# Two-convolution block on eight cores: shared sums move to the result's place, and half a spilled image moves into the freed work space

## The chip, the cores and the metric

The kernel runs on the 8 cores of one Trainium2 chip. Every core runs the same program on its own inputs, and there is no exchange between cores. The metric is the device time of the slowest core in microseconds (us).

## What is computed

```
xq = round(x / max|x| * 127) / 127 * max|x|          (x: 32 x 128 x 56 x 56, float32)
y1 = conv3x3(xq, quantized w1)                       (128 to 128 channels, padding 1)
z  = relu(batch_norm(y1, gamma1, beta1))             (statistics over all images and pixels)
zq = round(z / max|z| * 127) / 127 * max|z|
y2 = conv3x3(zq, quantized w2)
out = relu(batch_norm(y2, gamma2, beta2) + x)
```

The quantization range of x, the batch statistics and the range of z each need all 32 images before the next step can begin. So the work falls into stages with hard borders.

## The kernel before, in words

Each core computes the first convolution for all 128 channels of all 32 images, and the second one for its own 16 output channels. One image is 128 partitions x 3136 float32 numbers (1568 KB). `ring` in SBUF holds 15 images (slots 0 to 14) and a sixteenth place, slot 15 (`SLOTS` in the code), which is a work space in the first convolution.

- **Stage A** (to about 164 us): SP loads all images one after another, and DVE finds the largest absolute value (lines 700 and 737).
- **Stage B** (about 164 to 469 us): the first convolution. An image is cut into 4 chunks, so there are 128 chunks, counted by g. For each chunk PE computes sums that two output rows share (weights `SHARED_ROW`, lines 468 and 470, from `u`, which DVE adds up at line 755), then sums that two output columns share (lines 499 and, in a "nested" chunk, 505, from `v12` and `v12_odd`, which POOL adds up at lines 390 and 398), and then each output's own sums (lines 517, 468, 470). The row sums lie in one PSUM bank and the column sums in the next. ACT copies both kinds to `shared` (line 607: 3 pieces of 196 numbers, or 4 in a nested chunk); POOL adds column sums to row sums in `shared` (line 409); DVE adds the own sums from PSUM, writes the chunk to its place in `ring`, and keeps the maximum (`combine`, line 779); DVE then takes the chunk's statistics (`count`, line 786). Between the copies of its first two chunks in an image ACT quantizes the next image (`quantize`, line 584). 61 of the 128 chunks are nested: the first and third of each image from the second image on, but for the very last.
- Stage B overwrites an image's slot with its result y1. 17 of the 32 results don't fit and are written to DRAM (`y1_d`, `y_spill` in the profile), as the slots are needed for further images. These transfers are done by about 356 us.
- **Border B to C** (about 469 to 475 us): statistics on DVE. SP loads the first of the 17 spilled images into slot 15 in three parts, as the work space comes free (lines 351, 355 and 357), and part of x for the end (line 353).
- **Stage C** (about 475 to 565 us): ACT and DVE turn y1 into quantized z (lines 629 and 881), PE convolves it (line 551), DVE takes y2 out (lines 870, 874). SP loads the other 16 spilled images (lines 363, 365, 369) and this core's x (line 374), each as soon as both engines have read the image that lay in the slot.
- **Stage D** (to the end): statistics of y2, the sum with x (DVE, line 911), relu (ACT, line 638), and the stores of 6.4 MB (SP, line 379).

Every engine works through a fixed list in program order. Semaphores order the engines: `shared_done` (PE has both kinds of shared sums), `shared_out` (ACT has copied them), `summed` (POOL has added), `own_done` (PE), `combined` (DVE), `first_ready` (DVE has quantized a third of the first image). PE may write the shared banks of chunk g when `shared_out` has reached g - 1. SP's queue carries all large transfers and is served in order of issue.

## Time and profile before

| | before |
|---|---|
| median of 3 runs (596.0 to 596.84) | 596.8 us |
| the profiled execution's own time | 594.81 us |
| its span, slowest core (2) | 593.0 us |
| spans of the eight cores | 589.3 to 593.0 us |
| busy: PE, DVE, ACT, POOL | 67%, 86%, 45%, 48% of the span |
| moved by DMA | 148.33 MB |

The span is the time from the first to the last instruction of a core; the execution's own time is 1.8 us more. "Busy" of PE counts pipelined matmuls with modelled ends. The word "issue" in a chain means that an engine waited for nothing that the profile shows. A buffer's name in a row is that of the whole tensor: `ring` stands for images and work space alike, `w_t` for `w2_t`, `u` for all that is kept in that room.

### The profile page before, as it was taken

The page shows a single profiled execution, that of the slowest core. Times are in us where ns is not written, and L with a number is a line of the kernel's source. Part 1 is how long each engine was busy: PE and PEld are TensorE (multiplying, and loading weights), DVE is VectorE, ACT ScalarE, POOL GpSimd, SP SyncE. Part 2 cuts the span into 40 slices and gives each one's busy share as a digit, 9 for nine tenths or more (in the row PEclk, how much of TensorE's full clock was granted, in tenths as well). Part 3 has the DMA queues.
Part 4 walks back from the last instruction along what each step waited for, and adds up shares of the span by engine and source line. Part 5 has one row for each costly group of instructions (what it writes and reads, how often), then busy time and mean ns, then how long its engine had stood idle before and what let it go on. Part 6 is the DMA issues. An engine that isn't in the chain of part 4 may idle for free.

```text
span 593.0 us, 10756 instructions; the slowest of 8 cores (589.3 to 593.0 us)
## 1 busy us (share of the span) xinstructions
PE 396.9 (67%) x4314; PEld 303.2 (51%) x4314; DVE 509.9 (86%) x836; ACT 269.6 (45%) x254; POOL 286.5 (48%) x268
## 2 busy tenths in 40 slices
PE   0000000000699999999999999999999997887610
PEld 0000000000367877888787778878777675565400
DVE  1189998677989999999999999999999986786484
ACT  0000000000056666575666657566665485676455
POOL 4000000000069999999999999999999500000000
PEclk9999999999999999999999999999999999999965
DMA  8999999999705999999999980000000399999988
GB/s 246 333 341 344 343 340 347 342 339 334 250 15 197 279 312 336 315 349 320 348 322 333 327 281 2 1 2 1 1 2 2 75 317 338 338 341 341 337 323 292
DMA packets 18481, 148.33 MB, mean 250 GB/s; under 512 B 2176, under 2 KB 3712, under 8 KB 8064
## 3 DMA queue, kind: packets, MB, share of 16 engines
q1 hardware_dynamic: 17568, 146.26, 73.8%
q10 hardware_dynamic: 864, 1.39, 0.9%
q8 instruction: 34, 0.56, 0.4%
q14 instruction: 15, 0.12, 0.1%
HBM read 113.92 MB, written 33.72 MB: 249 GB/s over the span
## 4 chain that ended last, share of the span: by engine, by line
DVE 53%; DMA 22%; issue 12%; PE 8%; ACT 3%; SPq 0%; POOL 0%; ACTq 0%; DVEq 0%
DVE ring L786 17%; DVE ring L779 15%; DMA ring<-x 11%; DVE ring L700 9%; DMA ring<-y_spill 7%; PE psum L551 6%; DVE u L755 6%; DMA ring<-gamma_rows 4%; ACT ring L638 2%; DVE by_image L800 1%; PE psum L450 1%; ACT q L629 1%; DVE by_image L779 1%; DVE taps_and_x L911 1%; DVE q L766 0%
## 5 line engine op out<-in xcount | busy, mean ns | idle before, releaser
L409 POOL TENSOR_TENSOR ring<-ring 128x392 f32<-128x392 f32 (+1 forms) x128 | 188.2, 1471 | 24.4 <-ACT ring L607 15.7
L584 ACT ACTIVATE q<-ring,numbers 128x1680 uint16<-128x1680 f32 (+1 forms) x62 | 105.5, 1702 | 119.4 <-DVE numbers L743 119.4
L517 PE MATMUL psum<-q,taps_and_x 128*128 128x196 f16 x1512 | 153.6, 249 | 0.1
L607 ACT COPY ring<-psum 128x588 f32<-128x588 f32 (+1 forms) x128 | 92.7, 724 | 111.3 <-PE psum L505 66.8
L390 POOL TENSOR_TENSOR ring<-q 128x420 f16<-128x420 f16 (+1 forms) x65 | 59.8, 920 | 159.5 <-DVE q L766 159.5
L517 PEld LDWEIGHTS psum<-q,taps_and_x 128*128 128x128 f16 x1512 | 132.9, 96 | 0.3 <-DVE by_image L779 0.3
L786 DVE BATCH_NORM_STATS2 ring<-ring 128x6 f32<-128x392 f32 x252 | 129.2, 551 | 0.1
L779 DVE CUSTOM_DVE_ANT_0 ring<-psum,ring 128x784 f32<-128x784 f32 x128 | 122.4, 956 | 2.0 <-POOL ring L409 1.9
L700 DVE TENSOR_REDUCE ring<-ring 128x1 f32<-128x3136 f32 x29 | 97.8, 3414 | 14.5 <-DMA ring<-x 14.5
L450 PE MATMUL psum<-w_t 128*128 128x384 f16 x92 | 18.9, 349 | 110.2 <-DVE ring L737 109.6
L470 PE MATMUL psum<-u,taps_and_x 128*128 128x392 f16 x256 | 86.2, 337 | 0.2 <-DVE u L755 0.2
L551 PE MATMUL psum<-q,w_t 128*32 128x392 f16 x1536 | 72.5, 342 | 16.5 <-issue 13.1
L470 PE MATMUL psum<-q,taps_and_x 128*128 128x392 f16 x268 | 79.7, 338 | 0.0
L629 ACT ACTIVATE q<-ring,numbers 128x1568 uint16<-128x1568 f32 x32 | 57.9, 1813 | 33.0 <-PE psum L551 23.9
L551 PEld LDWEIGHTS psum<-q,w_t 128*32 128x32 f16 x1536 | 52.7, 96 | 36.3 <-issue 24.1
L450 PEld LDWEIGHTS psum<-w_t 128*128 128x128 f16 x92 | 8.6, 103 | 119.9 <-issue 110.5
L755 DVE TENSOR_TENSOR u<-q 128x812 f16<-128x812 f16 (+1 forms) x65 | 63.7, 980 | 0.1
L881 DVE TENSOR_SCALAR q<-ring,numbers 128x1568 uint16<-128x1568 f32 x32 | 35.1, 1100 | 25.1 <-PE psum L551 17.0
L468 PE MATMUL psum<-q,taps_and_x 128*128 128x392 f16 x134 | 45.3, 338 | 0.0
L468 PE MATMUL psum<-u,taps_and_x 128*128 128x392 f16 x128 | 43.1, 337 | 0.0
L499 PE MATMUL psum<-ring,taps_and_x 128*128 128x196 f16 x256 | 42.2, 246 | 0.0
L499 PEld LDWEIGHTS psum<-ring,taps_and_x 128*128 128x128 f16 x256 | 24.5, 96 | 21.5
(104 smaller groups left out, 284.2 us busy)
## 6 DMA issues: line engine op xcount, KB each, us to landing
ring<-x SPq DMA_DIRECT2D x46, 1568.0 KB, 35.8
y_spill<-ring SPq DMA_DIRECT2D x17, 1568.0 KB, 15.0
ring<-y_spill SPq DMA_DIRECT2D x15, 1568.0 KB, 26.2
ring<-x SPq DMA_DIRECT2D x12, 392.0 KB, 25.7
ring<-x_own SPq DMA_DIRECT2D x3, 1568.0 KB, 41.0
out<-ring SPq DMA_DIRECT2D x12, 392.0 KB, 4.8
ring<-y_spill SPq DMA_DIRECT2D x2, 784.0 KB, 9.0
ring<-w ACTq DMA_DIRECT2D x2, 576.0 KB, 20.8
```

Source lines behind the costliest of these rows:

```text
L409: nc.gpsimd.tensor_tensor(here[:, 0:2 * rows].rearrange("p (r k) n -> p r k n", k=2), here[:, 2:4].rearrange("p (r k) n -> p r k n", r=1). ...
L468: return pe.matmul(out, weights, crossed, start=start, stop=stop)
L470: return pe.matmul(out, weights, both, start=start, stop=stop)
L499: mm = pe.matmul(shared_psum[:, g % 2, 2], w1_t[:, 5 * k + 1, :], v12[:, half, at + k:at + k + CP, :], start=(k == 0), stop=(k == 1))
L517: mm = pe.matmul(bank, w1_t[:, ODD_ROW * row + 5 * k + weight, :], rows(c, row + 2 * k)[:, :, AT_COL[at_col]:AT_COL[at_col] + W2], start=( ...
L551: mm = pe.matmul(psum[32 * row:32 * row + 32, r % Y2_BANKS, 0:N2], w2_t[:, ky, dx, :, :].rearrange("p k o -> p (k o)"), q[:, r % 2, first: ...
L584: nc.scalar.activation(pixels(p, lo, hi), pixels_in(p, lo, hi), ACT.Identity, bias=v("raised"), scale=v("x_steps")).then_inc(q_ready, 1)
L607: nc.scalar.copy(shared[:, g % 2, 2:2 + parts], shared_psum[:, g % 2, 0:parts]).then_inc(shared_out, 1)
L700: nc.vector.tensor_reduce(x_max[:, a:a + 1], ring[:, a % SLOTS, :], AX.X, ALU.max, apply_absolute_value=True).then_inc(range_found, 1)
L755: nc.vector.tensor_tensor(u[:, h, lo:hi, :], q[:, p % 2, first + 2 * lo:first + 2 * hi - 1:2, :], q[:, p % 2, first + 1 + 2 * lo:first + 2 ...
L779: nc.vector.tensor_tensor_reduce(y1_chunk(g), own_psum[:, g % 2], shared[:, g % 2, 0:4], 1.0, LOWEST, ALU.add, ALU.max, tops[:, g:g + 1]). ...
L786: op = nc.vector.bn_stats(stats[:, p % 2, 2 * c + e, :], y1_chunk(g)[:, 2 * e:2 * e + 2, :])
```

## The change

`shared` (2352 numbers in each partition) is gone. ACT now makes two copies for each chunk. The first takes the row sums straight to the chunk's own place in `ring` (the last two of its four pieces), as soon as PE signals them with the new semaphore `rows_done`; in the first image it waits until the whole image has been quantized, since it overwrites its slot. The second takes the column sums to a small buffer `cols` (784 numbers). POOL adds from there to the chunk's place, and DVE's `combine` reads its second operand from the same place that it writes. The work space shrinks from 3133 numbers to 1565, and numbers 1565 to 3135 of the slot's 3136 are loaded from the spilled image already in stage B; at the border only 1565 are left. The raw weights of the second convolution, which pass through the slot in stage A, are put in another place of it.

```diff
-        shared = small(2 * 6 * CN2).rearrange("p (g k n) -> p g k n", g=2, k=6)
+        cols = small(2 * 2 * CN2).rearrange("p (g r n) -> p g r n", g=2, r=2)
...
+        UNUSED = used[0]
...
+            sp.dma_start(ring[:, SLOTS, UNUSED:HW], y1_d[:, place_at(SLOTS), UNUSED:HW]).then_inc(x_loaded[SLOTS], 16)
             sp.dma_start(x_held, x_own[:, TAPS * P // 2:(XE - 1) * N2]).then_inc(early_loaded, 16)
...
-            sp.wait_ge(combined, B * CH - 1)
-            sp.dma_start(ring[:, SLOTS, 0:6 * CN2], y1_d[:, place_at(SLOTS), 0:6 * CN2]).then_inc(x_loaded[SLOTS], 16)
             sp.wait_ge(own_done, B * CH)
             sp.dma_start(x_early, x_own[:, 0:TAPS * P // 2]).then_inc(early_loaded, 16)
             sp.wait_ge(combined, B * CH)
-            sp.dma_start(ring[:, SLOTS, 6 * CN2:KEPT], y1_d[:, place_at(SLOTS), 6 * CN2:KEPT]).then_inc(x_loaded[SLOTS], 16)
+            sp.dma_start(ring[:, SLOTS, 0:KEPT], y1_d[:, place_at(SLOTS), 0:KEPT]).then_inc(x_loaded[SLOTS], 16)
             sp.wait_ge(aggregated, B)
-            sp.dma_start(ring[:, SLOTS, KEPT:HW], y1_d[:, place_at(SLOTS), KEPT:HW]).then_inc(x_loaded[SLOTS], 16)
+            sp.dma_start(ring[:, SLOTS, KEPT:UNUSED], y1_d[:, place_at(SLOTS), KEPT:UNUSED]).then_inc(x_loaded[SLOTS], 16)
...
-                here = shared[:, g % 2]
+                here = y1_chunk(g)
                 rows = 2 if (p, c) in NESTED else 1
                 nc.gpsimd.tensor_tensor(here[:, 0:2 * rows].rearrange("p (r k) n -> p r k n", k=2),
                                         here[:, 2:4].rearrange("p (r k) n -> p r k n", r=1).broadcast_to([P, rows, 2, CN2]),
-                                        here[:, 4:4 + rows].rearrange("p (r k) n -> p r k n", k=1).broadcast_to([P, rows, 2, CN2]),
+                                        cols[:, g % 2, 0:rows].rearrange("p (r k) n -> p r k n", k=1).broadcast_to([P, rows, 2, CN2]),
                                         ALU.add).then_inc(summed, 1)
...
+                    mm.then_inc(rows_done, 1)
...
+                    act.wait_ge(rows_done, g + 1)
+                    if p == 0:
+                        act.wait_ge(first_ready, len(FIRST))
+                    nc.scalar.copy(y1_chunk(g)[:, 2:4], shared_psum[:, g % 2, 0:2])
                     act.wait_ge(shared_done, g + 1)
                     if g >= 2:
                         act.wait_ge(combined, g - 1)
-                    parts = 4 if (p, c) in NESTED else 3
-                    nc.scalar.copy(shared[:, g % 2, 2:2 + parts], shared_psum[:, g % 2, 0:parts]).then_inc(shared_out, 1)
+                    rows = 2 if (p, c) in NESTED else 1
+                    nc.scalar.copy(cols[:, g % 2, 0:rows], shared_psum[:, g % 2, 2:2 + rows]).then_inc(shared_out, 1)
...
-                nc.vector.tensor_tensor_reduce(y1_chunk(g), own_psum[:, g % 2], shared[:, g % 2, 0:4],
+                nc.vector.tensor_tensor_reduce(y1_chunk(g), own_psum[:, g % 2], y1_chunk(g),
                                                1.0, LOWEST, ALU.add, ALU.max, tops[:, g:g + 1]).then_inc(combined, 1)
```

ACT's list at the start of stage B, before the change (the copies of the first four chunks, with the second half of the next image quantized after the first, and a nested chunk):

```order
L584 ACTIVATE q<-ring,numbers 128x60x28 [waits rate_ready,cleared]
L607 COPY ring<-psum 128x588 [waits shared_done]
L584 ACTIVATE q<-ring,numbers 128x52x28
L607 COPY ring<-psum 128x588 [waits shared_done]
L607 COPY ring<-psum 128x588 [waits combined,shared_done] x2
L607 COPY ring<-psum 128x784 [waits combined,shared_done]
```

and the same chunks with the change:

```order
L591 ACTIVATE q<-ring,numbers 128x60x28 [waits rate_ready,cleared]
L613 COPY ring<-psum 128x2x196 [waits first_ready,rows_done]
L618 COPY ring<-psum 128x196 [waits shared_done]
L591 ACTIVATE q<-ring,numbers 128x52x28
L613 COPY ring<-psum 128x2x196 [waits first_ready,rows_done]
L618 COPY ring<-psum 128x196 [waits shared_done]
L613 COPY ring<-psum 128x2x196 [waits first_ready,rows_done]
L618 COPY ring<-psum 128x196 [waits combined,shared_done]
L613 COPY ring<-psum 128x2x196 [waits first_ready,rows_done]
L618 COPY ring<-psum 128x196 [waits combined,shared_done]
L613 COPY ring<-psum 128x2x196 [waits rows_done]
L618 COPY ring<-psum 128x392 [waits combined,shared_done]
```

Each copy has become two with a wait each, and in the first image the first of them also waits for `first_ready`, ahead of the quantization.

SP's list from the last image load of stage B to the first loads of stage C, before the change:

```order
L337 DMA ring<-x 128x3136 [waits aggregated,stored3]
L345 DMA taps_and_x<-x_own 128x880
L347 DMA u<-diagonal 128x128 [waits shared_done]
L348 DMA u<-same_channel 128x152
L349 DMA u<-x_own 128x392
L351 DMA ring<-y_spill 128x1176 [waits combined]
L353 DMA taps_and_x<-x_own 128x1472 [waits own_done]
L355 DMA ring<-y_spill 128x1820 [waits combined]
L357 DMA ring<-y_spill 128x140 [waits aggregated]
L363 DMA ring<-y_spill 128x1568 [waits odd_rows_read]
```

and with the change:

```order
L344 DMA ring<-x 128x3136 [waits aggregated,stored3]
L352 DMA ring<-y_spill 128x1571
L353 DMA taps_and_x<-x_own 128x880
L355 DMA u<-diagonal 128x128 [waits shared_done]
L356 DMA u<-same_channel 128x152
L357 DMA u<-x_own 128x392
L359 DMA taps_and_x<-x_own 128x1472 [waits own_done]
L361 DMA ring<-y_spill 128x1428 [waits combined]
L363 DMA ring<-y_spill 128x137 [waits aggregated]
L369 DMA ring<-y_spill 128x1568 [waits odd_rows_read]
```

1571 numbers of each partition have moved ahead of the wait for `shared_done`, and the transfer that stood ahead of the wait for `own_done` (1176 numbers) is gone. The lists of PE, POOL and DVE keep their order.

## Rows read from the trace of the kernel before

**Rows 1.** Cores: span and mean granted TensorE clock.
```profile
core 1: 591.9 us, clock 0.975
core 2: 593.0 us, clock 0.979
```

**Rows 2.** Windows: busy PE, PEld, DVE, ACT, POOL, each (x instructions); clock; DMA share, GB/s.
```profile
420.00:440.00 20.00, 20.00 (x177) 15.69 (x176) 20.00 (x40) 12.16 (x13) 18.61 (x18) 1.00 0.01 2
...
468.00:478.00 10.00, 8.88 (x74) 4.63 (x76) 7.92 (x23) 5.01 (x7) 2.90 (x9) 1.00 0.90 216
```

**Rows 3.** Waits from 180 to 460 us: POOL's; there are none of PE or DVE.
```profile
POOL ring L409 <- ACT ring L607: 10.8, 30, 0.4
```

**Rows 4.** Groups of instructions from 180 to 460 us, shapes apart.
```profile
L786 DVE BATCH_NORM_STATS2 ring<-ring 128x6 f32<-128x392 f32 x238 | 122.0, 551 | 0.0
L779 DVE CUSTOM_DVE_ANT_0 ring<-psum,ring 128x784 f32<-128x784 f32 x119 | 113.7, 955 | 0.0
...
L755 DVE TENSOR_TENSOR u<-q 128x812 f16<-128x812 f16 x59 | 58.3, 988 | 0.0
...
L607 ACT COPY ring<-psum 128x784 f32<-128x784 f32 x60 | 48.8, 813 | 64.8 <-PE psum L505 64.8
...
L607 ACT COPY ring<-psum 128x588 f32<-128x588 f32 x59 | 38.0, 643 | 38.7 <-PE psum L499 38.7
```

**Rows 5.** Timeline of PE in one image: row sums, column sums, own sums.
```profile
411.61 0.33 PE L470 MATMUL psum<-u,taps_and_x 128*128 128x392 f16 x1
411.78 0.34 PE L468 MATMUL psum<-u,taps_and_x 128*128 128x392 f16 x1
...
412.47 1.57 PE L517 MATMUL psum<-q,taps_and_x 128*128 128x196 f16 x16
413.88 0.33 PE L470 MATMUL psum<-u,taps_and_x 128*128 128x392 f16 x1
```

**Rows 6.** Timelines of ACT, POOL and DVE in the same image.
```profile
412.67 0.81 ACT L607 COPY ring<-psum 128x784 f32<-128x784 f32 x1 [1.97 <-PE psum L505]
...
413.56 1.86 POOL L409 TENSOR_TENSOR ring<-ring 128x784 f32<-128x784 f32 x1
...
414.72 1.14 DVE L755 TENSOR_TENSOR u<-q 128x812 f16<-128x812 f16 x1
...
419.73 0.85 DVE L755 TENSOR_TENSOR u<-q 128x812 f16<-128x812 f16 x1
```

**Rows 7.** Timeline at the start of stage B.
```profile
166.25 1.25 DVE L766 TENSOR_SCALAR q<-ring,numbers 128x1456 uint16<-128x1456 f32 x1
...
166.65 1.60 ACT L584 ACTIVATE q<-ring,numbers 128x1456 uint16<-128x1456 f32 x1
...
167.57 1.32 POOL L390 TENSOR_TENSOR ring<-q 128x420 f16<-128x420 f16 x1 [0.86 <-DVE q L766]
...
170.98 0.97 DVE L779 CUSTOM_DVE_ANT_0 ring<-psum,ring 128x784 f32<-128x784 f32 x1
```

**Rows 8.** Timeline of SP's queue at the border from stage B to C.
```profile
468.27 0.43 SPq L351 DMA_DIRECT2D ring<-y_spill  x1
468.74 0.43 SPq L353 DMA_DIRECT2D taps_and_x<-x_own  x1
...
475.79 0.32 SPq L363 DMA_DIRECT2D ring<-y_spill  x1
476.50 0.37 SPq L365 DMA_DIRECT2D ring<-y_spill  x1
```

**Rows 9.** Issue to landing, from the answers on lines 363 and 365.
```profile
DMA to landing us min/median/max: 8.2/8.2/8.2
...
DMA to landing us min/median/max: 9.8/9.8/9.8
```

**Rows 10.** Chain that ended last, in stage C.
```profile
520.45 40.47 DMA ring<-y_spill
```

**Rows 11.** Timeline of DVE on core 1: its last image in stage C.
```profile
559.02 1.10 DVE L881 TENSOR_SCALAR q<-ring,numbers 128x1568 uint16<-128x1568 f32 x1 [3.04 <-PE psum L551]
```

More of the change, by code:

```diff
@@ L170, in build_program @@
         g21, g01 = (early[:, (10 + 3 * k) * P:(13 + 3 * k) * P] for k in range(2))
-        w2_raw = ring[:, SLOTS, 6 * CN2:6 * CN2 + 9 * P]
+        w2_raw = ring[:, SLOTS, UNUSED:UNUSED + 9 * P]
         w_own = early[:, 16 * P:16 * P + 9 * OC].rearrange("p (t o) -> p t o", t=9)
@@ L241, in build_program @@
         u_ready = sem("u_ready")
+        rows_done = sem("rows_done")
         shared_done = sem("shared_done")
@@ L300, in z_rows_of, with y1_chunk @@
             return z_rows(r).bitcast(U16)[:, :, 1:1 + W].rearrange("p (i e) (k b) -> p e k i b", e=2, k=2)[:, e]
+        def y1_chunk(g):
+            p, c = divmod(g, CH)
+            return ring[:, slot_b(p), :].rearrange("p (x c n) -> p x c n", x=4, c=CH)[:, :, c, :]
         def halves_before(p):
@@ L491, in _ @@
                     for kx in range(3):
-                        taps_of(shared_psum[:, g % 2, 0:2], w1_t[:, SHARED_ROW + kx, :],
-                                u[:, half, at:at + CP, :], kx, kx == 0, kx == 2)
+                        mm = taps_of(shared_psum[:, g % 2, 0:2], w1_t[:, SHARED_ROW + kx, :],
+                                     u[:, half, at:at + CP, :], kx, kx == 0, kx == 2)
+                    mm.then_inc(rows_done, 1)
                     if p == 0 and c < len(FIRST):
@@ L769, in round_first @@
                 add_rows(0, *FIRST_PAIRS[k])
-            def y1_chunk(g):
-                p, c = divmod(g, CH)
-                return ring[:, slot_b(p), :].rearrange("p (x c n) -> p x c n", x=4, c=CH)[:, :, c, :]
             def combine(g):
```

## Prediction, made before the changed kernel was run

> **What bounds the kernel now.** I read the spans of the cores first. The slowest is core 2 with 593.0 us, core 1 follows 1.1 us behind it [rows 1]. The profiled execution took 594.81 us, 1.8 us more than its span; the median of the runs is 596.8, 2.0 us above that. I sum against the profiled execution and carry the difference over to the median. A measurement of this kernel tells about 0.2% (1.2 us) from no change.
>
> Then I read windows, the waits in them and the groups behind them. In stage B both PE and DVE are busy in all of 20 us, and POOL in 18.61 of 20 [rows 2]. From 180 to 460 us neither PE nor DVE waits for anybody; POOL waits 10.8 us for ACT in 280 us [rows 3]. Which of the two full engines sets the pace? Two things in the timeline say PE. First, its starts are evenly spaced: row-sum matmuls of 392 columns follow each other after 0.17 us, and the 16 column matmuls from 412.47 to 413.88 us after 0.088 us each [rows 5]. An image has 24 of the first kind and 60 of the second: 24 x 0.174 + 60 x 0.088 = 9.45 us, and the images do come every 9.45 us (302 us for 32). So PE has no gap to fill. Second, DVE's full time is elastic. `u<-q` (line 755) takes 0.85 us at 419.73, but 1.14 us at 414.72, where POOL's nested addition runs until 415.42, and it ends 0.44 us after POOL does [rows 6]. DVE is held up 0.28 us in each image by POOL, and POOL's addition begins 0.08 us after ACT's copy ends, which began when PE had its column sums. DVE's own work is thus nearer 9.17 us an image, and it is tied to PE's phase through ACT and POOL.
>
> A rule stands against this reading. The Trainium skill (Perfetto Trace Analysis, Identifying the Most-Contended Engine) takes the engine with the highest occupancy as the bottleneck, and judges PE by its weight loads, not by its matmul time. By that rule DVE (20.00 of 20) would bound stage B and PE (15.69 of 20) would not; I keep it as rival 1.
>
> In stage C the chain follows one transfer of a spilled image for 40.47 us from 520.45 [rows 10]: one of 1568 KB that moves in 4.6 us at the rate below had to queue for most of that. The queue is already backed up at the start: the 784 KB of line 363, issued at 475.79, land after 8.2 us, those of line 365, issued at 476.50, after 9.8 us [rows 8, 9], so 2.3 us apart, or 339 KB/us. From then on the transfers run without a pause until the last image has landed.
>
> **The change, part by part.**
>
> *Two copies for one on ACT.* The copies of 588 and 784 numbers take 643 and 813 ns [rows 4], so 0.17 us for 196 numbers and 0.13 fixed: 392 numbers cost 0.47 us, 196 cost 0.30. A plain chunk goes from 0.64 to 0.77 us, a nested one from 0.81 to 0.94: 0.13 x 4 = 0.5 us an image on an engine that is busy 12.16 of 20 us [rows 2], so 0 on the path. What counts is the end of the second copy. In a nested chunk it is now the copy of 392 numbers alone after PE's last column sum, as the row sums were copied while PE still worked: `shared_out` comes 0.34 us earlier. After a quantization, where ACT arrives late, it comes some 0.2 us earlier, since the nested copy ahead got shorter too. So POOL's waits stay or shrink, its nested addition starts 0.1 to 0.3 us earlier, and DVE's stall of 0.28 us an image mostly goes. PE's pace hides this: it has no wait to lose, so 0 us. What is late next is PE itself; DVE and POOL will show short waits for PE and ACT instead. If instead the copies were slower than I think, ACT has 7 us of 20 as cover.
>
> *The place of the sums.* ACT, POOL and DVE now work in four pieces of 196 numbers instead of one piece. No row has this for ACT or POOL. For DVE the nearest are line 786, which reads two such pieces in 551 ns for 392 numbers (1.41 ns each), and line 779, which reads one piece, writes four and needs 955 for 784 (1.22 each) [rows 4]. From these, pieces cost nothing to 0.19 x 392 = 75 ns; a gain has no source. I take 0, since line 779 is the same instruction and already writes the pieces. At 75 ns, four an image are 0.30 us, just the stall that goes, so 0 to 1 us in all. POOL has 1.39 us in 20 free, 0.66 an image [rows 2].
>
> *The start of stage B.* ACT's first copy must now wait for DVE's last rounding, which ends at 167.50, instead of 166.10; the quantization behind it on ACT, at 166.65 with 1.60 us [rows 7], starts at about 168.35 and ends at 169.95; the second chunk's copies end at 170.6, POOL's addition at 171.65, and DVE's second `combine` starts at 171.8 instead of 170.98 [rows 7]: 0.8 us late. The first chunk is not late: POOL isn't done with `v12` before 168.89 anyway [rows 7]. Behind that `combine` on DVE stand the statistics, `u` of the next image, and the third `combine`. PE writes a chunk's own sums once the `combine` two chunks before is done, and a chunk takes it 9.45 / 4 = 2.4 us, so 0.8 us fit into its lead. DVE then wins back up to 0.28 us an image. So 0 on PE's path, and 0.8 us if DVE sets the pace.
>
> *The end of stage B.* DVE arrives at the last two chunks with its stall gone and then waits for PE's own sums: up to 0.2 us earlier. This moves the start of stage C, but there the transfers decide: 0 for core 2.
>
> *The half image.* 785 KB are loaded after the last image load of stage B, when the queue stands empty until 468 us (DMA share 0.01, [rows 2]): 0 there. At the border 1568 KB become 783. 785 KB at 339 KB/us are 2.3 us. From below: the first transfer of the border goes, issued at 468.27, and the next is issued at 468.74 [rows 8], so the stream starts up to 0.47 us later. From above: the whole border moved only 216 KB/us [rows 2], at which 785 KB are 3.6 us. I take 2.3 - 0.47 = 1.8 us, because the backlog that is left (8.2 us of landing less 2.3) still leaves line 363 no free queue, so nothing of it is lost to an idle gap.
>
> *What arrives at the end.* The last landing, stage C's end and stage D move 1.8 us forward on core 2. Core 1 is different: its last image waited 3.04 us for PE, not for a transfer [rows 11]. If it gains only the 0.2 us, it ends at 591.7 and becomes the slowest; if all move, the slowest ends at 591.2. I take 1.6 us: 593.0 to 591.4.
>
> **Sum:** 594.8 - 1.6 = 593.2 for the execution like the profiled one, and 596.8 - 1.6 = **595.2 us** for the median.
>
> **Rivals.**
>
> 1. *DVE sets the pace of stage B* (12%). For it: no idle time on DVE. Against it: PE's even spacing and the stretched line 755. Then the 0.8 us of the start stay, and with no stall given back: 596.8 - 1.6 + 0.8 = 596.0. If the stall is given back and PE is not the limit, up to 0.28 x 31 = 8.7 us would be won: 586.5; only 2% of the 12, since PE's spacing leaves no room.
> 2. *The transfer was hidden anyway* (12%): stage C is paced by PE on all cores, as on core 1, and a transfer that lands early only lengthens the wait. Gain 0.2 to 0.5 us: 596.4. Against it: the long chain through one transfer.
> 3. *Pieces cost more than the stall gives* (8%), the case on the slower side. Work space and images lie in the same memory, but `combine` now reads the very numbers it writes, in pieces. It decides from 70 ns a `combine` (the 0.28 us stall over four). At 120 ns DVE needs 9.17 + 0.48 = 9.65 us an image, 0.20 above PE's 9.45: 31 x 0.20 = 6.2 us lost, 1.6 won, 601.4.
> 4. *The border gives more* (8%): the removed bytes ran at the border's slow rate and nothing is lost at the start: 3.6 us, 593.2.
>
> That the load does not go early is ruled out by SP's list: it stands ahead of the wait for `shared_done`.
>
> **Numbers.** The forecast holds 60%, with 594.4 to 596.0 as its own spread, since runs of one kernel lie 0.8 us apart. The range of 8 in 10 takes in rival 4 and most of rivals 1 and 2: 593.3 to 597.0. Faster by over 0.2% (under 595.6): three quarters of the forecast (0.45), rival 4 (0.08), the 0.02 of rival 1, and a tail of the others (0.02), so 0.57. Slower by over 0.2%: rival 3 and a little of rival 1, 0.10. Within: 0.33.
>
> **What the changed profile would show.** If right: in stage B line 755 near 0.86 us on the mean instead of 0.99, short waits of DVE for PE or POOL, images still every 9.45 us, stage B's end no later; `combine` within 10 ns of 955; the transfer of line 363 landing after about 6.4 us instead of 8.2; the last image's wait in stage C still for a transfer on core 2, and its start near 559. Wrong if the pitch of the images changes, if `combine` or POOL's addition get longer, or if the last images on the slowest core wait for PE.

## The result, and the profile after

Two samples, each with its own runs of the kernel before on the same chip:

| sample | this | before | this / before [95%] |
|---|---|---|---|
| changed, first | 595.62 us (21 runs) | 596.31 us (21 runs) | 0.9984 [0.9978, 0.9991] |
| changed, second | 598.87 us (11 runs) | 599.96 us (21 runs) | 0.9979 [0.9968, 0.9989] |

0.9984 of 596.3 us is a gain of 0.95 us, with an interval of 0.5 to 1.3 us; the second sample gives 0.7 to 1.9 us. The forecast was a gain of 1.6 us. The ratio compares fast runs alone and is not the quotient of the two medians, which would give 0.7 and 1.1 us. The profiled execution of the changed kernel took 596.1 us and spans 594.3 us; that of the kernel before took 594.8 us, less than any of its 21 runs here (595.28 to 597.02). So the two spans must not be subtracted. Stage A, which the change does not touch but for the place of the second convolution's raw weights, ended at 165.4 us on the mean of the cores in the one and at 163.9 in the other, which is as large as the difference of the spans. I compare from stage to stage instead. Stage A ends here where DVE begins to quantize the first image, and stage B where it begins the last `combine`.

The cores of the changed kernel (span and clock), which answer to [rows 1]:

```profile
core 1: 593.5 us, clock 0.977
core 2: 593.3 us, clock 0.977
core 3: 594.3 us, clock 0.977
```

Core 3 is the slowest now, and cores 1 and 2 lie within 1 us of it.

The chain that ended last, from the page (shares of the span by engine), and under it the head of the same chain inside stage B alone:

```profile
PE 58%; DMA 22%; DVE 14%; ACT 3%; issue 2%; SPq 0%; POOL 0%; ACTq 0%; DVEq 0%
```
```profile
by line: PE psum L524 44.5%; PE psum L476 29.9%; PE psum L474 15.0%; PE psum L506 7.1%; PE psum L512 3.5%
```

In stage B the chain runs through PE and through nothing else. In the kernel before, the same view ran through DVE and none of PE (core 2; the other seven cores look alike in both kernels):

```profile
by line: DVE ring L786 32.7%; DVE ring L779 30.7%; issue 21.0%; DVE u L755 11.5%; DVE by_image L800 2.9%; DVE by_image L779 1.1%; DVE ring L795 0.2%; DVEq L761 0.2%; DVE numbers L748 0.0%; DVE ring L796 0.0%; DVE numbers L751 0.0%; DVE numb
```

With both engines busy all the time, such a chain stays on the one at which it enters the stage, and does not tell which sets the pace: from PE's first matmul of stage B to the end of its last one, 303.47 us pass in both kernels, to 0.01 us on every core. What changed is the end: the last `combine` began 303.70 us behind PE's first matmul and begins 303.52 us behind it now.

The waits from 180 to 460 us (in total, times, longest), which answer to [rows 3]:

```profile
ACT ring L613 <- PE psum L476: 92.4, 59, 1.7
POOL ring L415 <- ACT ring L618: 20.8, 62, 0.4
```

POOL's wait for ACT doubled, from 10.8 to 20.8 us, as its plain additions take 1041 ns on the mean where they took 1126. DVE and PE still wait for nobody. The groups of the same stretch (busy us, mean ns of one, idle before), which answer to [rows 4]:

```profile
L785 DVE CUSTOM_DVE_ANT_1 ring<-psum,ring 128x784 f32<-128x784 f32 x119 | 113.7, 956 | 0.0
L415 POOL TENSOR_TENSOR ring<-ring 128x784 f32<-128x784 f32 x60 | 111.3, 1855 | 4.5 <-ACT ring L618 0.3
L415 POOL TENSOR_TENSOR ring<-ring 128x392 f32<-128x392 f32 x60 | 62.5, 1041 | 20.5 <-ACT ring L618 20.5
...
L766 DVE TENSOR_TENSOR u<-q 128x812 f16<-128x812 f16 x60 | 59.6, 994 | 0.0
L613 ACT COPY ring<-psum 128x392 f32<-128x392 f32 x119 | 57.8, 486 | 94.4 <-PE psum L476 92.4
...
L618 ACT COPY ring<-psum 128x392 f32<-128x392 f32 x59 | 29.0, 492 | 0.0
...
L618 ACT COPY ring<-psum 128x196 f32<-128x196 f32 x60 | 20.2, 336 | 0.0
```

Three things are to be seen. `combine` (line 785 now) takes 956 ns where it took 955: reading and writing the result's place in pieces costs it nothing. The copies are 486 and 336 ns against the 470 and 300 of the estimate, still without effect. And `u<-q` (line 766 now) did not get shorter: 994 ns, where 988 stood before and 860 was forecast.

One image of stage B, POOL, ACT and DVE, which answers to [rows 6]; PE's matching group of 16 starts at 414.14:

```profile
413.28 0.33 PE L476 MATMUL psum<-u,taps_and_x 128*128 128x392 f16 x1
...
414.39 0.49 ACT L618 COPY ring<-psum 128x392 f32<-128x392 f32 x1
...
414.96 1.87 POOL L415 TENSOR_TENSOR ring<-ring 128x784 f32<-128x784 f32 x1 [0.15 <-ACT ring L618]
...
416.11 1.15 DVE L766 TENSOR_TENSOR u<-q 128x812 f16<-128x812 f16 x1
```

From the first row-sum matmul of the chunk to POOL's nested addition are 414.96 - 413.28 = 1.68 us; before it was 413.56 - 411.61 = 1.95 [rows 5, 6]. The addition does start 0.27 us earlier against PE, as the two copies were to bring about. But `u<-q` starts earlier too, again while POOL adds, and ends 0.43 us after POOL does, at its old length.

The border and the start of stage C, core 3 (windows: PE, PEld, DVE, ACT, POOL; clock; DMA share; GB/s), which answers to [rows 2]:

```profile
468.00:478.00 10.00, 9.16 (x56) 4.76 (x53) 8.99 (x27) 4.88 (x11) 3.46 (x10) 1.00 0.75 175
477.00:478.00 1.00, 0.71 (x5) 0.20 (x2) 1.00 (x2) 1.00 (x2) 0.00 (x0) 1.00 0.73 226
478.00:479.00 1.00, 0.88 (x20) 0.70 (x24) 0.32 (x1) 1.00 (x2) 0.00 (x0) 1.00 0.82 214
480.00:485.00 5.00, 5.00 (x120) 3.80 (x115) 4.22 (x7) 3.84 (x3) 0.00 (x0) 1.00 0.99 287
```

And SP's queue in the same place, which answers to [rows 8]:

```profile
472.87 0.33 SPq L363 DMA_DIRECT2D ring<-y_spill  x1
477.34 0.32 SPq L369 DMA_DIRECT2D ring<-y_spill  x1
478.04 0.32 SPq L371 DMA_DIRECT2D ring<-y_spill  x1
```

The DMA share of the 10 us fell from 0.90 to 0.75; part of that is only the window, as stage B ended 1.5 us later in this execution. When stage C's first load is issued (line 369 now, 477.34) the queue is no longer full: 0.73 of it is busy in this microsecond and 0.82 in the next. On core 2 of the kernel before, where that load was issued at 475.79, the two microseconds behind it are fuller:

```profile
476.00:477.00 1.00, 0.59 (x13) 0.37 (x16) 0.77 (x1) 1.00 (x2) 0.00 (x0) 1.00 0.90 274
477.00:478.00 1.00, 1.00 (x29) 0.77 (x25) 0.00 (x0) 1.00 (x1) 0.00 (x0) 1.00 1.12 353
```

The first load lands after 6.5 us, the second, issued 0.70 us behind it, after 8.8. In stage C the chain still follows a spilled image:

```profile
522.54 39.34 DMA ring<-y_spill
```

### The profile page after: what moved, and what is told of

It is laid out like the page before. It is cut to its first block, busy times and chain, and to the rows that moved or that the text cites. A ratio compares the mean times of both kernels' runs of the same rounds, so it can differ in the third digit from the quotient of the medians.

```text
span 594.3 us, 10888 instructions; the slowest of 8 cores (590.1 to 594.3 us)
## 1 busy us (share of the span) xinstructions
PE 398.6 (67%) x4314; PEld 302.4 (51%) x4314; DVE 509.1 (86%) x836; ACT 277.3 (47%) x382; POOL 280.9 (47%) x268
## 4 chain that ended last, share of the span: by engine, by line
PE 58%; DMA 22%; DVE 14%; ACT 3%; issue 2%; SPq 0%; POOL 0%; ACTq 0%; DVEq 0%
PE psum L524 22%; PE psum L476 15%; DMA ring<-x 11%; DVE ring L711 9%; PE psum L474 8%; PE psum L558 7%; DMA ring<-y_spill 7%; DMA ring<-gamma_rows 4%; PE psum L506 4%; ACT ring L649 2%; PE psum L512 2%; PE psum L456 1%; ACT q L640 1%; DVE taps_and_x L917 1%; SPq L338 0%
## 5 line engine op out<-in xcount | busy, mean ns | idle before, releaser
L415 POOL TENSOR_TENSOR ring<-ring 128x392 f32<-128x392 f32 (+1 forms) x128 | 182.8, 1428 | 29.8 <-ACT ring L618 25.6
L613 ACT COPY ring<-psum 128x392 f32<-128x392 f32 x128 | 62.2, 486 | 103.7 <-PE psum L476 99.8
L558 PE MATMUL psum<-q,w_t 128*32 128x392 f16 x1536 | 73.8, 346 | 15.9 <-issue 12.3
L618 ACT COPY ring<-psum 128x196 f32<-128x196 f32 (+1 forms) x128 | 52.5, 410 | 0.0
```

Of the source, the lines that this page charges most:

```text
L415: nc.gpsimd.tensor_tensor(here[:, 0:2 * rows].rearrange("p (r k) n -> p r k n", k=2), here[:, 2:4].rearrange("p (r k) n -> p r k n", r=1). ...
L558: mm = pe.matmul(psum[32 * row:32 * row + 32, r % Y2_BANKS, 0:N2], w2_t[:, ky, dx, :, :].rearrange("p k o -> p (k o)"), q[:, r % 2, first: ...
```

## The experiments

All edits are to the changed kernel. The twelve kernels ran in four groups, each beside runs of the kernel before on the same chip, and are told by question. The kernel before took 594.3 us in the first group and 599.9 to 600.2 in the other three, so only ratios are compared. A difference in us below is a difference of two ratios times 597 us. The changed kernel has two samples, 0.9984 and 0.9979, neither from the first group, and differences from both are given.

**How much do the two sides of the noise weigh?** `before_again` is the kernel before under a new name.

> The kernel before, unchanged, against itself: ratio 1.000 with an interval that shows what a difference here means. Its profile is a second sample of what one execution alone can't tell: when stage A ends (163.2 to 164.4 us on the eight cores of the first profile) and how long stage C takes (82.2 to 86.2 us from the first to the last quantization). Theory 'bytes': stage C's length is set by the bytes that are left, so it stays near these. Theory 'chance of the execution': both move by 1 us or more without any edit.

Measured: 0.9999 [0.9990, 1.0008], 594.37 us against 594.28. One ratio is thus good to about 0.0009, or 0.5 us, and a difference of two ratios to 0.7 to 0.9 us; what lies nearer together than that is not told apart.

**Which part of the change gives the time?** `late_half` keeps the copies and the sums' place but loads the half of the spilled image at the border again:

```diff
             next_x(B - SLOTS - 1)
-            sp.dma_start(ring[:, SLOTS, UNUSED:HW], y1_d[:, place_at(SLOTS), UNUSED:HW]).then_inc(x_loaded[SLOTS], 16)
...
             sp.dma_start(x_last, x_own[:, (XE - 1) * N2:XE * N2]).then_inc(early_loaded, 16)
+            sp.dma_start(ring[:, SLOTS, UNUSED:HW], y1_d[:, place_at(SLOTS), UNUSED:HW]).then_inc(x_loaded[SLOTS], 16)
```

> The changed kernel with its one early transfer (785 KB of the spilled image) moved back to the border, where the 588 KB transfer of the kernel before stood; copies and sums as changed. Theory 'bytes on the path': 1.8 to 2.3 us slower than the changed kernel, so ratio to before about 1.001 to 1.003. Theory 'given back at the start of stage C' (there the transfers run below their full rate whether 785 KB more are queued or not): within 0.5 to 1 us of the changed kernel, ratio about 1.000. If the copies themselves had a price, the ratio is above 1.003.

Measured: 0.9994 [0.9984, 1.0004]. Against the changed kernel's 0.9984 and 0.9979 the early load is worth 0.6 to 0.9 us, which with the error of 0.7 to 0.9 us is only just told from nothing, and the rest of the change 0.0006 x 597 = 0.4 us, which is not told from nothing. The half image is the larger term by these numbers; its 1.8 us in the sum lie above them by more than the error against the first sample and at its edge against the second.

**What are 785 KB worth at other places?** Three kernels leave bytes out: `r16_less` 776 KB of stage C's first load, `r31_less` 784 KB of its last image, `x_early_less` 728 KB of the border. `filler` adds 320 KB to the border.

`r16_less`:

```diff
-                    sp.dma_start(ring[:, j, HW // 2:HW], y1_d[:, place_at(r), HW // 2:HW]).then_inc(x_loaded[j], 16)
+                    sp.dma_start(ring[:, j, HW // 2:HW // 2 + 16], y1_d[:, place_at(r), HW // 2:HW // 2 + 16]).then_inc(x_loaded[j], 16)
```

`r31_less`:

```diff
-                sp.dma_start(ring[:, j, :], y1_d[:, place_at(r), :]).then_inc(x_loaded[j], 16)
+                part = slice(0, HW // 2 if r == B - 1 else HW)
+                sp.dma_start(ring[:, j, part], y1_d[:, place_at(r), part]).then_inc(x_loaded[j], 16)
```

`x_early_less`:

```diff
-            sp.dma_start(x_early, x_own[:, 0:TAPS * P // 2]).then_inc(early_loaded, 16)
+            sp.dma_start(x_early[:, 0:16], x_own[:, 0:16]).then_inc(early_loaded, 16)
```

`filler`:

```diff
...
+            sp.wait_ge(x_loaded[SLOTS], 16)
             sp.dma_start(x_last, x_own[:, (XE - 1) * N2:XE * N2]).then_inc(early_loaded, 16)
+            sp.dma_start(ring[:, SLOTS, HW - 640:HW], y1_d[:, place_at(SLOTS), HW - 640:HW]).then_inc(x_loaded[SLOTS], 16)
```

> The changed kernel, but of the second half of the first image that stage C reloads only 16 numbers are loaded, so 776 KB less are moved some 7 us behind the border, and image 16 is computed from other data in part. Theory 'bytes': 2.3 us faster than the changed kernel (ratio to before 0.9945). Theory 'given back': about 1 us or less, as for the 785 KB of the change.

Measured: 0.9967 [0.9955, 0.9979], 0.0017 or 0.0012 below the changed kernel, or 0.7 to 1.0 us for 776 KB.

> The changed kernel, but of the last spilled image only the first half is loaded: 784 KB less in the middle of the full-rate stretch, and image 31 is computed from other data in part. Theory 'bytes': 2.3 us faster than the changed kernel (ratio to before 0.9945). Theory 'PE paces stage C': 0 to 0.5 us. Theory 'given back at the border': the full 2.3 us here, since nothing is below the full rate at this place.

Measured: 0.9944 [0.9932, 0.9956], 0.0040 or 0.0035 below, or 2.1 to 2.4 us for 784 KB: the time that they take at the full rate of stage C (2.3 us at 339 KB/us). So the kernel's end does hang on stage C's transfers. Its slowest core has no wait for a transfer left at the end; its chain there is PE and PE's own pauses ("issue"):

```profile
515.93 14.04 PE psum L559 x209
529.98 2.89 issue
532.86 6.11 PE psum L559 x110
```

> The changed kernel, but of the 736 KB of x that SP loads at the border (for the end of the kernel) only 16 numbers a partition are loaded, and the output of the first images has other data added. Theory 'gap' (the changed kernel's transfers of the border are done before the first load of stage C can begin, so the queue runs empty there, and bytes taken from the border only widen that): 0 to 0.5 us faster than the changed kernel, and in the profile the DMA share some 7 to 9 us behind the last combine falls further. Theory 'bytes on the path': 2.2 us faster, ratio to before 0.9947.

Measured: 0.9977 [0.9968, 0.9986]. Beside the changed kernel's 0.9979 that is 0.1 us for 728 KB, beside its 0.9984 it is 0.4 us. The queue shows why, in two windows of core 4:

```profile
478.00:479.00 1.00, 0.81 (x5) 0.51 (x6) 0.96 (x2) 0.83 (x1) 0.00 (x0) 1.00 0.13 37
479.00:480.00 1.00, 0.66 (x5) 0.20 (x2) 1.00 (x2) 1.00 (x2) 0.00 (x0) 1.00 0.00 0
```

It has gone dry before stage C's first load is issued: what is left out turns into idle time.

> The changed kernel with 320 KB more at the border: the last 640 numbers a partition of the image that it has loaded early are loaded once more. Theory 'gap': the 320 KB go where the queue ran empty, 0 to 0.4 us slower than the changed kernel. Theory 'bytes on the path': 0.94 us slower, ratio to before 1.000.

Measured: 0.9979 [0.9968, 0.9990]: 320 KB more at the border cost nothing that shows. From 728 KB less to 320 KB more the border is flat, then 785 KB more (`late_half`) cost 0.6 to 0.9 us. None of these is the full rate, at which 728 KB would be 2.1 us and 320 KB 0.9. The numbers look like a threshold: bytes ahead of stage C's first load cost their time only as far as they keep the queue full behind its issue. With errors of 0.7 to 0.9 us they do not show it, as a constant quarter of the full rate would fit them too; the traces must tell.

What happens to the first two loads of stage C, the mean over the 8 cores of the us from issue to landing (in brackets the range); how long after the issue of the first one the last transfer of the border lands; and how busy the queue is in the 2 us behind that issue:

| kernel | first (784 KB) | second (784 KB, issued 0.7 us later) | border's last landing | queue busy |
|---|---|---|---|---|
| before | 7.3 (6.2 to 8.4) | 9.2 (8.2 to 10.2) | 4.6 later | 0.98 |
| before_again | 7.2 (6.1 to 8.7) | 9.1 (8.1 to 9.9) | 4.0 later | 0.93 |
| late_half | 6.8 (5.7 to 7.7) | 8.9 (8.2 to 9.9) | 3.8 later | 0.93 |
| filler | 6.4 (5.6 to 7.4) | 8.7 (7.3 to 10.1) | 2.7 later | 0.90 |
| changed | 6.4 (5.3 to 6.8) | 9.0 (6.6 to 9.8) | 2.0 later | 0.73 |
| changed, second sample | 5.9 (4.2 to 7.0) | 8.4 (5.4 to 9.9) | 1.6 later | 0.58 |
| x_early_less | 5.3 (4.2 to 6.8) | 7.6 (5.6 to 9.5) | 0.4 earlier | 0.32 |

This is the step that the forecast missed. The changed kernel's border is still under way for some 2 us when stage C's first load is issued, and yet the queue runs short. A load needs time of its own before it fills the queue: where `c_little`, told below, makes this first load 8 KB, it still lands only after 1.7 to 2.2 us. A backlog that lasts no longer than that would leave a hole, and the hole is there in the last column. With nothing ahead of it the load of 784 KB takes 5.3 us on the mean (4.2 to 6.8), over twice its 2.3 us at the full rate. The change brings the first load forward by 0.8 to 1.4 us and the second by 0.1 to 0.9. The hole is followed by a slower stretch: from 5 to 12 us behind the issue 298 and 305 GB/s move in the changed kernel and 330 in the kernel before (mean of the cores, two samples each). In `x_early_less` both loads land another 0.6 to 1.4 us earlier and the kernel ends no earlier; there too 301 GB/s follow the hole.

From 6 us ahead of the end of the last `combine` to 24 us behind it, 7.66 and 7.69 MB moved in the kernel before and 7.74 in `late_half`, against 6.94 and 7.04 in the changed kernel, which had 0.80 MB (the 785 KB) less to move. By these executions all but 0 to 0.2 MB (0.5 us) of the lead is gone by then. Nor is stage C shorter: 84.3 and 83.4 us from its first to its last quantization before, 83.6 in `late_half`, 84.5 and 84.1 in the changed kernel. One execution of each cannot show a gain of 1 us, so where the gain of the ratios lies is not seen in any trace. For core 2 of the kernel before, on which the forecast rested, 8.2 us stood in the rows [rows 9]; the mean of the cores was 7.3.

**Who sets the pace of stage B?** `dve_quarter` and `dve_half` give DVE one more operation an image (a maximum over 192 or 384 numbers that nobody reads), behind the statistics:

```diff
                     aggregate(p - 1)
+                    nc.vector.tensor_reduce(v("top"), w2_t[:].rearrange("p y x k o -> p (y x k o)")[:, 0:192], AX.X, ALU.max)
```

> The changed kernel with one more instruction on DVE in each image of stage B but the first: a maximum over 192 numbers of w2_t, some 0.26 us. Theory 'PE sets the pace, and the 0.3 us by which line 766 is stretched is DVE's slack': stage B keeps its 304.8 us, line 766's long form falls from 1.15 us towards 0.86. Theory 'DVE sets the pace': stage B grows by 31 x 0.26 = 8 us.

Measured: 0.9979 [0.9970, 0.9989], the ratio of the changed kernel's second sample. The operation takes 289 ns. Stage B lasts 304.77 us on the mean of the cores, as without it, and PE still takes 303.47 us for its matmuls on every core. The row that pays is `u<-q`, 893 ns on the mean where it was 994:

```profile
L766 DVE TENSOR_TENSOR u<-q 128x812 f16<-128x812 f16 x59 | 52.7, 893 | 0.0
```

> The same with 384 numbers, some 0.46 us, more than the slack of 0.3: by 'PE sets the pace, slack 0.3', stage B grows by about 31 x 0.16 = 5 us, less what DVE's lead of part of a chunk takes up once, and PE shows waits for DVE; by 'DVE sets the pace' 14 us; if DVE's slack is larger than 0.46, nothing.

Measured: 0.9996 [0.9987, 1.0006], 0.7 to 1.0 us slower than the changed kernel; stage B lasts 305.54 us, 0.77 longer, for 31 operations of 488 ns (15 us of added work). In the timeline of DVE the added operation and the two `u<-q` of an image:

```profile
414.85 0.49 DVE L838 TENSOR_REDUCE numbers<-w_t 128x1 f32<-128x384 f16 x1
415.26 0.56 DVE L766 TENSOR_TENSOR u<-q 128x812 f16<-128x812 f16 x1
419.42 1.02 DVE L766 TENSOR_TENSOR u<-q 128x812 f16<-128x812 f16 x1
```

The two took 0.85 + 1.15 = 2.00 us in the changed kernel and take 1.58 here; the operation adds 0.41 us (it ends 0.08 after `u<-q` begins) and `u<-q` gives 0.42 back. So DVE had about 0.4 us to give in each image, and not the 0.28 that I had read. But here its room is used up. PE takes 304.08 us for its matmuls on all eight cores, 0.61 more, and 0.45 of that is one pause on each core, the same everywhere. On core 0:

```profile
232.02 0.56 DVE L761 TENSOR_TENSOR numbers<-numbers 128x1 f32<-128x1 f32 x1
...
235.03 1.10 DVE L766 TENSOR_TENSOR u<-q 128x812 f16<-128x812 f16 x1
...
236.23 0.33 PE L476 MATMUL psum<-u,taps_and_x 128*128 128x392 f16 x1 [0.45 <-issue]
```

A DVE operation that takes 0.15 us in the changed kernel takes 0.56 once (on some cores it is the next one, line 762), `u<-q` ends late, at 236.13, and PE's row sums begin 0.10 us behind it. The view calls the pause "issue", but its timing says that PE waits for `u`. The last `combine` is another 0.16 us later behind PE, which makes up the 0.77. The chain of stage B runs through DVE again. So PE sets the pace up to 0.29 us of added work an image, and at 0.41 DVE begins to.

**Is stage C paced by its transfers or by PE?** `c_little` leaves out seven eighths of each spilled image (of the first, nearly all), some 23 MB:

```diff
-                    sp.dma_start(ring[:, j, HW // 2:HW], y1_d[:, place_at(r), HW // 2:HW]).then_inc(x_loaded[j], 16)
+                    sp.dma_start(ring[:, j, HW // 2:HW // 2 + 16], y1_d[:, place_at(r), HW // 2:HW // 2 + 16]).then_inc(x_loaded[j], 16)
...
-                    sp.dma_start(ring[:, j, 0:HW // 2], y1_d[:, place_at(r), 0:HW // 2]).then_inc(x_loaded[j], 16)
+                    sp.dma_start(ring[:, j, 0:16], y1_d[:, place_at(r), 0:16]).then_inc(x_loaded[j], 16)
...
-                sp.dma_start(ring[:, j, :], y1_d[:, place_at(r), :]).then_inc(x_loaded[j], 16)
+                sp.dma_start(ring[:, j, 0:HW // 8], y1_d[:, place_at(r), 0:HW // 8]).then_inc(x_loaded[j], 16)
```

> The changed kernel with the loads of the 16 images that stage C reloads cut to an eighth (image 16 to 32 numbers a partition), so some 23 MB less are moved, and these images are computed from other data in part. Theory 'transfers set stage C': its 84 us fall to what PE needs, 31 images of 2.14 us and its own gaps, 67 to 77 us, and the kernel is 7 to 17 us faster. Theory 'PE's pauses in stage C come from its instructions being fetched behind the full queue': the pauses of 1.5 to 2.3 us that the profile calls issue shrink to under 0.5 us each. If they stay, they are not the queue's.

Measured: 0.9688 [0.9673, 0.9702], 580.88 us against 600.16. Stage C, from the first quantization to the last, shrinks from 84.5 to 69.4 us. The 30 us of core 5 in which PE has no gap, where core 3 of the changed kernel has PE busy for 23.38:

```profile
490.00:520.00 30.00, 30.00 (x670) 20.65 (x665) 27.99 (x42) 25.04 (x15) 0.00 (x0) 1.00 0.32 83
```
```profile
490.00:520.00 30.00, 23.38 (x502) 16.87 (x498) 21.08 (x32) 18.71 (x11) 0.00 (x0) 1.00 0.99 333
```

PE alone would do stage C in 69 us; the transfers make it 84. They do so in two ways that this run does not separate: images land late, and PE's own pauses ("issue"), 12.3 us in the changed kernel's trace, are only 2.7 us in this one (told at the end).

**Can the dip at the start of stage C be used?** `first_quarter` splits the first odd half's quantization in two, so that stage C's first load goes as two loads of 392 KB, the first of them one half-quantization earlier:

```diff
...
             for r in range(SLOTS + 1, B):
                 j = SLOT_C[r]
                 if r == SLOTS + 1:
+                    sp.wait_ge(first_quarter, 1)
+                    sp.dma_start(ring[:, j, HW // 2:3 * HW // 4], y1_d[:, place_at(r), HW // 2:3 * HW // 4]).then_inc(x_loaded[j], 16)
                     sp.wait_ge(odd_rows_read, AFTER_C[r] + 1)
-                    sp.dma_start(ring[:, j, HW // 2:HW], y1_d[:, place_at(r), HW // 2:HW]).then_inc(x_loaded[j], 16)
+                    sp.dma_start(ring[:, j, 3 * HW // 4:HW], y1_d[:, place_at(r), 3 * HW // 4:HW]).then_inc(x_loaded[j], 16)
...
+                if r == 0:
+                    for k, done in enumerate((first_quarter, odd_rows_read)):
+                        nc.vector.tensor_scalar(z_rows_of(r, 1)[:, k], sums_of(r, 1)[:, k], v("z_scale"), v("z_bias"),
+                                                ALU.mult, ALU.add).then_inc(done, 1)
+                    return
```

> The changed kernel, with DVE's first quantization of stage C cut in two, so that SP can issue the first load of stage C (392 KB of image 16) some 0.5 us earlier, before the other half of DVE's work is done. Theory 'gap': the first load ends the gap in the queue, so up to 0.5 us faster than the changed kernel, ratio to before 0.9976 to 0.998, and the DMA share 7 to 8 us behind the last combine rises. Theory 'bytes on the path': no change, ratio as the changed kernel's 0.9984.

Measured: 0.9971 [0.9962, 0.9980]. It was run again beside the changed kernel:

> The changed kernel once more, on one chip with the next: ratio to before 0.9984 as first measured, if chips do not differ. Its profile is a second sample of the gap in the queue: theory 'gap' wants the DMA share behind the border's transfers below 0.9 for some 2 us again, at 7 to 9 us behind the start of the last combine.

> The kernel with the early first load of stage C once more, beside the changed kernel on the same chip. Theory 'gap': 0.3 to 0.8 us faster than the changed kernel, ratio to before 0.9971 to 0.998. If the first difference was chance between chips: equal to the changed kernel beside it within 0.2 us.

Measured: the changed kernel 0.9979 [0.9968, 0.9989], `first_quarter` 0.9974 [0.9965, 0.9983]. It beats the kernel before by 1.7 and 1.6 us, and lies 0.8 us below the changed kernel's first sample and 0.3 us below the one beside it. It is the fastest kernel measured here that computes all of the reference, but the intervals overlap, so its lead over the changed kernel is open. In the 2 us behind its first load the queue is busy 0.78 and 0.86, against 0.73 and 0.58 in the changed kernel.

## Why the prediction was right and where it was not

The direction and the range held: a small gain, and by `late_half` most of it out of the half image. Measured are 0.95 and 1.25 us (0.16 and 0.21%) where 1.6 were forecast, and 0.57 of the chance had gone to more than 0.2%. The term that makes the forecast came only to a half or less, as a step in it failed. Step by step:

- *PE sets the pace of stage B* (against rival 1): shown by `dve_quarter`, where 9 us of added DVE work cost nothing, and by PE's 303.47 us on every core in the kernel before, the changed one and this. In `dve_half` 15 us cost 1.0 at most, and DVE begins to hold PE up. The images keep their pitch, as forecast. The rule that takes the busiest engine for the bottleneck (the Trainium skill, Perfetto Trace Analysis, Identifying the Most-Contended Engine) would have named DVE, 20.00 us of 20; the runs decide against it here, since part of that time is one operation that is long or short by where it falls against POOL's additions.
- *Two copies on ACT cost nothing*: right, with sizes 16 and 36 ns off. ACT had the room.
- *`shared_out` and POOL's addition 0.1 to 0.3 us earlier*: right, 0.27 us.
- *"DVE's stall of 0.28 us an image mostly goes"*: wrong. Line 766 stayed at 0.99 us, and the short waits of DVE that were to be seen did not come either. The stretch lasts as long as `u<-q` runs beside the nested addition. What comes earlier for POOL comes earlier for `u<-q` as well. It cost the sum nothing, because the sum had put stage B at 0.
- *The pieces cost 0* (against rival 3): right, for `combine` with 956 ns against 955, and for POOL, whose nested addition takes 1855 ns against 1859 and the plain one 1041 against 1126.
- *The start of stage B 0.8 us late and absorbed*: right, with 0.63 us measured (the second `combine` begins 6.41 us behind PE's first matmul, before 5.78); at the eighth `combine` it is 0.28 us ahead of the kernel before. POOL and DVE show the wait in the profile after, and stage B is no longer for it:

```profile
172.14 1.02 POOL L415 TENSOR_TENSOR ring<-ring 128x392 f32<-128x392 f32 x1 [0.60 <-ACT ring L618]
...
173.29 0.97 DVE L785 CUSTOM_DVE_ANT_1 ring<-psum,ring 128x784 f32<-128x784 f32 x1 [0.63 <-POOL ring L415]
```

- *The end of stage B up to 0.2 us earlier*: right; stage B lasts 304.77 us where it lasted 304.94.
- *The half image, 1.8 us*: the term that was mis-sized. Measured are 0.6 to 0.9 us, the changed kernel against `late_half`. The step that failed is "the backlog that is left still leaves line 363 no free queue, so nothing of it is lost to an idle gap". It was read from core 2, whose first load took 8.2 us; the mean was 7.3, and from an 8.2 with 2.3 taken off I concluded that the queue was still full. But a landing time counts the load's own time too, and with nothing ahead a load of this size still takes 4.2 to 6.8 us. What was left of the backlog, 1.6 to 2.0 us, was too short: the queue was busy 0.73 and 0.58 in the 2 us behind the issue, where it had been 0.93 to 0.98.
- *The landing after about 6.4 us*: right as a number, 6.4 on the mean and 6.7 on core 2 (5.9 in the second sample), but by luck: by the reason just told it did not carry the gain that I had tied to it.
- *Core 1, held by PE, gains only 0.2 us*: not a trait of core 1. In `before_again` its last image waits for a transfer, and of the 32 last images of the two kernels' two executions only two waited for PE, core 1's in the kernel before and core 0's in the changed one. What it gains was not settled. Single executions scatter by more: stage A's end alone lies between 162.0 and 166.9 us over the cores of `before_again`. For the same reason the start of core 2's last image, forecast near 559 us, tells nothing: it was 560.9 and 557.8.
- *Rival 2, hidden anyway*: its mechanism is refuted, though its size (0.2 to 0.5 us) was not far below what was measured. Bytes left out late give their full 2.1 to 2.4 us (`r31_less`), and the last image of nearly every core waits for its transfer, so PE's matmuls are not what holds stage C. Rival 4, more than the full rate at the border: refuted, the border's bytes are the cheapest, 0 to 0.4 us for 728 KB.

That a byte is worth its full time at the last image (2.1 to 2.4 us) and less at stage C's first load and at the border (0.7 to 1.0, 0.6 to 0.9, 0.4 or nothing) is measured; the order among the last three lies within the error. That the hole in the queue and the slower stretch behind it are the whole reason is argued from the traces, and no run here separates the two.

## What to carry over

A transfer taken out of a busy stretch pays its full time only if the queue stays full behind it: look for the next transfer's issue, ask whether the backlog that is left outlasts the 2 us that a small load took here to land, and ask it on all cores and not on one. An engine that is busy in every microsecond need not be the bound if one of its operations has two lengths; add a little work to it and see who pays. A landing time is a sign of a backlog only beside the landing time of the same size on an empty queue.

## What the runs showed of the hardware

- PE's pauses in stage C, in which it waits for nothing that the profile shows, come with loaded DMA queues. The changed kernel has them about every 127 matmuls:

```profile
495.16 5.93 PE L558 MATMUL psum<-q,w_t 128*32 128x392 f16 x126 [1.80 <-issue]
503.40 5.92 PE L558 MATMUL psum<-q,w_t 128*32 128x392 f16 x127 [2.30 <-issue]
510.80 6.07 PE L558 MATMUL psum<-q,w_t 128*32 128x392 f16 x127 [1.48 <-issue]
```

  With `c_little` the same matmuls run 37.64 us without one:

```profile
483.71 37.64 PE L558 MATMUL psum<-q,w_t 128*32 128x392 f16 x828
```

  From 470 to 560 us they sum to 12.3 us (10 times) in the one and 2.7 us (2 times) in the other. An even spacing in instructions would fit the loading of PE's own instructions, but no run here shows that.
- `u<-q`, a DVE operation with two inputs from the images' memory, takes up to 1.15 us when it begins beside POOL's nested addition. When it begins first it takes 0.56 us, and the plain addition of POOL that begins meanwhile takes 1.17 us instead of 1.02 (`dve_half`). `combine` and the statistics keep their 956 and 551 ns beside the same additions. The Trainium skill (SBUF — State Buffer, Who interferes with whom) says that a DVE instruction with two SBUF inputs contends with a GpSimd instruction that reads SBUF, while one with at most one SBUF input, outside the two-port modes, does not. The rows agree: `combine` reads one input from PSUM.
- Behind a hole the queue does not come back to speed at once, though its share does. In the second microsecond behind the issue of stage C's first load 146 and 115 GB/s move in the changed kernel (mean of the eight cores, two samples), where 284 and 276 moved before. From 5 to 12 us behind it the rates are 298 and 305 against 330 in both. On one chip, too, `r31_less` and `r16_less`, which have the hole, move 318 and 290 there, and `before_again` and `late_half`, which have none, 330 and 331.
- A load of 8 KB, 16 numbers in each of 128 partitions, landed 1.7 to 2.2 us after its issue (`c_little`, line 369, eight cores).
